# A graph network's last pass: where the border tiles are added and the last statistics are taken

### What does this kernel compute?

```python
# 6250 nodes of 128 features, 100000 edges sorted by dst
edge_index_t = stack([src, dst], axis=1)
x = layernorm(x + attention_gnn(x, edge_attr_16, ...))       # first layer

def L1_gnn(r, e, a):                                         # second layer
    rij = r[a[:, 0]] * e
    rji = r[a[:, 1]] * e
    out = segment_sum(rij, a[:, 1], num_segments=6250)       # by dst
    out = out + segment_sum(rji, a[:, 0], num_segments=6250) # by src
    return out

x = layernorm(x + L1_gnn(x, edge_attr_128, edge_index_t))
```

### Which lines change?

In the last group VectorE makes all three one-hots, one behind the sums in each of quads 0, 1 and 2; they lie in the idle half of `O_c`, in the idle half of `ea_c` and in an idle third of `srow`. Each border quad is added by one operation of 128x512 to four fixed neighbouring blocks of `acc1`. As soon as the seven blocks of a piece have their border sums, `acc2` is added to them and their statistics are taken, within the collecting pass. The statistics lie in the idle end of `share`.

```diff
--- before.py
+++ after.py
@@ -1379,7 +1379,7 @@
         sb = lambda name, shape, dt=F32: ctx.enter_context(nc.sbuf_tensor(name, shape, dt))
         sem = lambda name: ctx.enter_context(nc.semaphore(name))
         S = NODE_STEP
-        stats = sb("stats2", [P, BLOCKS, 6])
+        stats = m.stats2
         sums, gaps, shift, var, dev, low = (sb(n + "2", [P, BLOCKS]) for n in ("sums", "gaps", "shift", "var", "dev", "low"))
         eps = sb("eps2", [P, 1])
         out, OUT0 = m.x1_out, 32
@@ -1422,11 +1422,6 @@
                 link = Chain(dve, chain)
                 link.n = m.norm_links
                 v.memset(eps[:, :], EPS_LN)
-                for lo, hi in PIECES:
-                    link(v.tensor_tensor(y[:, lo:hi, :], y[:, lo:hi, :], m.acc2[:, lo:hi, :], ALU.add))
-                    for b in range(lo, hi):
-                        last = v.bn_stats(stats[:, b, :], y[:, b, :])
-                link(last)
                 spread_of(v, link, stats, sums, gaps, shift, var).then_inc(var_ready, 1)
                 dve.wait_ge(dev_ready, 2)
                 link(v.reciprocal(dev[:, :], dev[:, :]))
@@ -1763,6 +1758,8 @@
         iota_bank = bank[6][:, 0:P]
         ea_bank = bank[7][:, :].rearrange("p (s f) -> p s f", s=QUAD)
         iota = C[:, C_IOTA:C_IOTA + P]
+        stats = m.stats2 = beyond[:, QUAD * (P + SW):QUAD * (P + SW) + 6 * BLOCKS].rearrange("p (b f) -> p b f", b=BLOCKS)
+        border_hot = (O[:, GROUPS % 2], ea[:, (GROUPS - 2) % 2], srow[:, (GROUPS - 3) % 3, :, 0:P])
         FAR, FAR_FROM, FAR_STEP = RES // QUAD, 4, 3
         MAIN = QUADS * GROUPS
         quad_of = lambda t, q: t[:, QUAD * q:QUAD * (q + 1), :]
@@ -1910,15 +1907,21 @@
                 def hot(g):
 
                     k = g % 2
-                    if g >= 2:
+                    into = O[:, k, :, :]
+                    if g <= GROUPS and g >= 2:
                         dve.wait_ge(tot_d, QUADS * (g - 1))
+                    if g == GROUPS + 1:
+                        dve.wait_ge(ea_ready, QUADS * (GROUPS - 1))
+                    if g == GROUPS + 2:
+                        dve.wait_ge(tot_s, by_source(QUADS * (GROUPS - 2) - 1) + 1)
                     if g >= GROUPS:
                         here = m.relR[:, G * (g - GROUPS):G * (g - GROUPS + 1)]
+                        into = border_hot[g - GROUPS]
                     else:
                         v.tensor_tensor(rel[:, k, :], m.dstT[:, G * g:G * (g + 1)], m.baseB[:, G * g:G * (g + 1)], ALU.subtract).then_inc(link_sem, 1)
                         dve.wait_ge(link_sem, g + 2)
                         here = rel[:, k, :]
-                    v.tensor_tensor(O[:, k, :, :], iota_bank.unsqueeze(1).to_broadcast([P, G, P]), here.unsqueeze(2).to_broadcast([P, G, P]), ALU.is_equal).then_inc(O_ready, 1)
+                    v.tensor_tensor(into, iota_bank.unsqueeze(1).to_broadcast([P, G, P]), here.unsqueeze(2).to_broadcast([P, G, P]), ALU.is_equal).then_inc(O_ready, 1)
 
                 def add(acc, block, part, u, done):
 
@@ -1953,11 +1956,20 @@
                 def border_sums(r):
 
                     n = MAIN + r
-                    into = windows(nc, dve, m.wtab, GROUPS, r)
                     dve.wait_ge(tot_d, n + 1)
-                    for u in range(QUAD):
-                        dve.wait_ge(added_d, QUAD * n + u - 1)
-                        add((m.acc1, m.acc2)[u % 2], into[u], bank[n % 3], u, added_d)
+                    if r == 0:
+                        dve.wait_ge(added_d, QUAD * MAIN)
+                    here = m.acc1[:, QUAD * r + 1:QUAD * (r + 1) + 1, :]
+                    v.tensor_tensor(here, here, bank[n % 3][:, :].rearrange("p (b f) -> p b f", b=QUAD), ALU.add).then_inc(added_d, 1)
+
+                def merge_and_norm(link, n, r):
+
+                    here = slice(NODE_STEP * n, NODE_STEP * (n + 1))
+                    dve.wait_ge(added_d, QUAD * MAIN + r + 1)
+                    link(v.tensor_tensor(m.acc1[:, here, :], m.acc1[:, here, :], m.acc2[:, here, :], ALU.add))
+                    for b in range(NODE_STEP * n, NODE_STEP * (n + 1)):
+                        last = v.bn_stats(stats[:, b, :], m.acc1[:, b, :])
+                    return last
 
                 source_lanes(0)
                 hot(0)
@@ -1976,16 +1988,20 @@
                             source_lanes(g + 1)
                             if far_of(g) is not None:
                                 far_source_lanes(far_of(g))
-                        if q == 2:
+                        if q == 2 and g + 1 < GROUPS:
                             hot(g + 1)
+                        if g + 1 == GROUPS and q < RGROUPS:
+                            hot(GROUPS + q)
                 sums(MAIN - 1)
                 dve.wait_ge(added_s, QUAD * (MAIN + FAR))
-                hot(GROUPS + 1)
+                link = Chain(dve, link_sem)
+                link.n = GROUPS + 1
                 for r in range(FAR):
                     border_sums(r)
-                    if r == QUADS - 1:
-                        hot(GROUPS + 2)
-                dve.wait_ge(added_d, QUAD * (MAIN + FAR))
+                    for n in range(NODE_ITERS):
+                        if r == -(-(NODE_STEP * (n + 1) - 1) // QUAD) - 1:
+                            last = merge_and_norm(link, n, r)
+                link(last)
 
             @block.tensor
             def _(pe):
@@ -2014,9 +2030,9 @@
                         pe.wait_ge(O_ready, g + 1)
                     if r == 0:
                         pe.wait_ge(kept, QUAD * MAIN)
-                    pe.wait_ge(added_d, QUAD * (n - 2))
+                    pe.wait_ge(added_d, QUAD * (n - 2) if r < 3 else QUAD * MAIN + r - 2)
                     for u in range(QUAD):
-                        last = nc.tensor.matmul(bank[n % 3][:, u * P:(u + 1) * P], O[:, g % 2, QUAD * (r % QUADS) + u, :],
+                        last = nc.tensor.matmul(bank[n % 3][:, u * P:(u + 1) * P], border_hot[r // QUADS][:, QUAD * (r % QUADS) + u, :],
                                                 last_rows[:, bass.ds(slots[u], 1), :].rearrange("p b f -> p (b f)"), start=True, stop=True)
                     last.then_inc(tot_d, 1)
```

### Where does the old version spend its time?

The page is one execution under the profiler, slowest core; times in us unless marked ns, Lnnn a source line. Parts: engine busy times, 40 slices in busy tenths (PEclk is TensorE's granted clock), DMA queues, the critical chain, the costliest instruction groups (busy, mean ns, idle before and its releaser), DMA issues. The chain is left out here.

```text
span 3430.4 us, 54925 instructions
## 1 busy us (share of the span) xinstructions
PE 1810.0 (53%) x9969; PEld 1671.6 (49%) x9969; DVE 1952.2 (57%) x4934; ACT 1330.9 (39%) x3873; POOL 2360.7 (69%) x2463
## 2 busy tenths in 40 slices
PE   3277777777777734343333333320556555656553
PEld 3276776776677733233233223320455555555553
DVE  6877767777767684222222222220777776777677
ACT  1154444444444631000000000000677777777662
POOL 2777777777767315777777777777577777777771
PEclk8577667677767866665665665665787877777776
DMA  4333333333333136475566655652766666566551
GB/s 117 63 72 74 70 70 70 66 72 68 69 66 64 39 88 180 142 197 161 158 161 170 162 158 161 175 127 60 200 184 182 169 169 179 163 172 170 163 144 49
DMA packets 685049, 430.91 MB, mean 126 GB/s; under 512 B 185620, under 2 KB 643630, under 8 KB 684718
## 3 DMA queue, kind: packets, MB, share of 16 engines
q1 hardware_dynamic: 603666, 255.15, 30.5%
q0 software_dynamic: 78336, 170.81, 18.2%
q10 hardware_dynamic: 2716, 1.37, 0.1%
HBM read 349.12 MB, written 77.99 MB: 125 GB/s over the span
## 5 line engine op out<-in xcount | busy, mean ns | idle before, releaser
L1588 POOL DMA_INDIRECT rows_by_src<-cross,idx_s x784 | 750.8, 958 | 293.3 <-issue 287.8
L798 POOL DMA_INDIRECT ring<-h_rows,src_idx x784 | 756.1, 964 | 272.8 <-issue 234.2
L1475 POOL DMA_INDIRECT share<-x_rows,src_idx x784 | 739.8, 944 | 263.4 <-issue 223.1
L1729 PE MATMUL bank<-acc_odd,OT_s 128*128 x1664 | 358.8, 389 | 695.1 <-DVE OT_s L1699 548.0
L1729 PEld LDWEIGHTS bank<-acc_odd,OT_s 128*128 128x128 f32 x1664 | 319.8, 273 | 734.6 <-issue 721.3
L1926 DVE TENSOR_TENSOR acc<-acc,bank 128x128 f32 x1664 | 464.9, 287 | 203.7 <-issue 118.9
L2000 PE MATMUL bank<-share,O_c 128*128 128x128 f32 x1568 | 307.1, 357 | 474.0 <-DVE share L1970 465.7
L1704 DVE TENSOR_TENSOR cross<-ea_s,bank 128x512 f32<-128x512 f32 x208 | 143.1, 688 | 722.1 <-DMA rows_by_src<-cross,idx_s 652.3
L2000 PEld LDWEIGHTS bank<-share,O_c 128*128 128x128 f32 x1568 | 266.5, 256 | 509.8 <-DVE share L1970 411.1
L1611 ACT COPY cross<-srcT 128x4 f32<-128x4 f32 x196 | 38.0, 197 | 912.1 <-DMA rows_by_src<-cross,idx_s 912.1
L1262 PE MATMUL bank<-ring,O_b 128*128 128x136 f32 x1664 | 341.3, 363 | 94.0 <-DVE ring L1155 85.3
(11 more groups left out here) (301 smaller groups left out, 2574.0 us busy)
## 6 DMA issues: line engine op xcount, KB each, us to landing
srow<-rows_by_src SPq DMA_DIRECT2D x98, 576.0 KB
dstR<-in_dst SPq DMA_DIRECT2D x98, 512.0 KB, 9.4
ea_s<-in_ea SPq DMA_DIRECT2D x98, 512.0 KB, 11.9
ea_c<-in_ea SPq DMA_DIRECT2D x98, 512.0 KB
ring<-h_rows,src_idx POOLq DMA_INDIRECT x784
rows_by_src<-cross,idx_s POOLq DMA_INDIRECT x784, 4.1
share<-x_rows,src_idx POOLq DMA_INDIRECT x784
ef<-in_ea SPq DMA_DIRECT2D x49, 128.0 KB
```

Source lines behind the costliest of these rows:

```text
L798: nc.gpsimd.indirect_dma_start(ring[:, x % RING, s, :], None, m.H, bass.IndirectOffsetOnAxis(ap=at, axis=0)).then_inc(rows_in[x % RING], 16)
L1475: nc.gpsimd.indirect_dma_start(m.got_rows[:, k, s, :], None, m.X1, at).then_inc(m.got[2 * QUADS + QUADS * k + q], 16)
L1588: p.indirect_dma_start(m.S, bass.IndirectOffsetOnAxis(ap=at, axis=0), cross[:, k, s, :], None).then_inc(put[k][q], 16)
L1729: last = nc.tensor.matmul(bank[q][:, u * P:(u + 1) * P], OT[:, k, QUAD * q + u, :], m.x1[:, bass.ds(blocks[u], 1), :].rearrange("p b f -> ...
```

### How long did it take before?

| what | before |
| --- | --- |
| median of 3 runs | 3432.46 us (3431.9 to 3439.92) |
| the profiled execution | 3432.16 us |
| its span | 3430.4 us |
| mean granted clock of TensorE | 0.697 |
| PE busy | 1810.0 us (53%) |
| VectorE (DVE) busy | 1952.2 us (57%) |
| ScalarE (ACT) busy | 1330.9 us (39%) |
| GpSimd (POOL) busy | 2360.7 us (69%) |

### Faster or slower?

Run time stayed within half a per cent, down by 0.46%.

| what | before | after |
| --- | --- | --- |
| median of 10 runs | 3430.58 us (3423.65 to 3439.92) | 3415.76 us (3407.68 to 3423.16) |
| ratio to before | | 0.9954, 95% interval 0.994 to 0.9968 |
| the profiled execution | 3432.16 us | 3415.19 us |
| its span | 3430.4 us | 3413.3 us |
| VectorE busy, operations | 1952.2 us, 4934 | 1947.3 us, 4898 |

By the ratio the kernel is faster by 0.46%, which is 15.8 us of 3430.58 (11.0 to 20.6 us by the interval); the two medians themselves are 14.8 us apart. VectorE's busy time fell by only 4.9 us: the greater part of the gain is not work that went away.

What follows compares the result with a forecast made beforehand. After the last gather's issue only VectorE's order of work was taken to bound the end: 15.3 us less in the stretch (43.0 to 27.7), 2.4 us more in the last group, net 12.9 us less: 3419.5 us, range 3415.5 to 3424.5.

Steps and rivals of the forecast that it cites:

- the last group's chain: Last group on VectorE: product, gap, sums and one-hot in series, 6.3 us a quad; fourth product 2.4 us later.
- the stretch: From the end of the last main sums to the first statistics operation: 27.7 us instead of 43.0, 15.3 us less.
- waits for TensorE: In the stretch: about 1 us for VectorE's waits on TensorE.
- border additions: In the stretch: twelve additions of 128x512 at 0.72 us each with gap, 8.6 us.
- gap of 0.87 us: Last group, VectorE: counted in each quad between 0.69 us of product and 2.35 us of sums.
- The seven merges and the barrier: In the stretch: seven merges with statistics stay on VectorE, 17.5 us; the barrier behind them, 0.6 us.
- TensorE just keeps up, two banks ahead: Border quads: TensorE needs 2.93 to 3.8 us for two, VectorE 3.9 us for two and a merge.
- The way to a slower time: Engines take turns, one-hots delay the last product 6.9 us: stretch 56 us, 3445 us in all; slower 0.02.

### Why the prediction came out as it did: direction and place right, the last group's chain wrong, the stretch too long

Two lengths are used here. The *stretch* runs from the end of the main loop's last sums to the first operation on the statistics. The *last group* runs from VectorE's first product in it (a product multiplies the gathered rows of a quad by the edge features) to the end of those last sums.

**The main cause.** The kernel became faster because VectorE's work behind the last gather was cut and packed almost without idle time into the stretch: 26.1 us instead of 43.0. Of the 16.9 us, 5.5 are work that went away, 4.6 are two one-hots that moved into waits of the last group, and 6.8 are idle time that is gone. Neither the additions by quads nor the merges and statistics between them do it alone. With additions by quads alone, in the kernel before, the stretch was 38.6 us, since VectorE then waited 8.1 us for TensorE. With the changed kernel's merges and statistics put back behind the barrier it was 37.4 us, with 11.0 us of such waits. With the additions put back to single ones at blocks from the table, and the merges left between them, it was 36.7 us. In the changed kernel TensorE's border quads run while VectorE is at merges and statistics, and VectorE is busy for 24.99 of 25.5 us.

**Direction, place and size of the whole.** I predicted 3419.5 us, 12.9 us less, with the gain in this stretch. The medians of ten runs are 3430.58 and 3415.76 us, 14.8 us apart; the ratio is 0.9954 (0.994 to 0.9968), about 15.8 us. The profiled executions show 16.9 us gained in the stretch and 0.3 us more in the last group, 16.6 us net. That is 3.7 us over the forecast, and all of it is cost that did not come: 2.1 us of delay in the last group, 1.0 us of waits for TensorE and 0.6 us of border additions.

**The last group: this step failed.** I said that once the last gather is issued only VectorE's own order of work counts, and had each quad on VectorE take product, gap, sums and one-hot one after another, 6.3 us, and so the last product 2.4 us later. It came 0.3 us later (16.89 us behind the first product instead of 16.58). The quads took 6.02, 5.41 and 5.46 us. Two things were wrong.

First, the last gather sets the last product. With no one-hot at all in the last group, VectorE waited 2.59 us for it and started the fourth product at 16.60 us, and the kernel before already stood at that limit with 16.58 us. In all eight profiled executions this product started 4.0 to 4.5 us behind the start of the last gather's issue. I had taken its start before for VectorE's own time without asking when its data had landed. Even the 0.3 us is not shown to be a price of the one-hots: three other executions with three one-hots had the fourth product at 16.70, 16.59 and 16.48 us.

Second, the gap of 0.87 us between product and sums is not part of every quad. It stands where the product itself had to wait for its gather, as all four did without one-hots; where the product followed a one-hot with its data long landed, there is none: the second product started at 3352.28 and its sums at 3352.88, the third at 3357.69 and 3358.28. A one-hot ahead of the product does not remove the gap by itself: the kernel before has 0.87 us behind its fourth product, which followed a one-hot, and in one execution 0.75 us stood behind a fourth product that did not wait at all. Most of these gaps are put down to issue, and two table reads stand between product and sums in the program. So I read them as the sequencer's reads, which start only when the wait for the gather has ended, and are hidden where VectorE is then still busy with a one-hot; no run isolates that. I had copied a gap into a chain in which it mostly does not arise.

**The stretch: right in kind, 1.6 us too long.** I forecast 27.7 us. The seven merges and the barrier came as forecast. The twelve border additions took 7.7 us, or 8.0 with the short gaps before the merges, not 8.6: two in 1.27 to 1.29 us, so 0.64 each, less than the 0.69 us that one of them lasts, since the next starts before the last has ended. The 1 us that I set aside for waits for TensorE was not needed: no border addition waited.

**"TensorE just keeps up, two banks ahead" held.** I gave TensorE 2.93 to 3.8 us for two border quads. Two took 4.05 us at the start of the stretch, a little more than the 3.8 us that VectorE needs for two quads and a merge (3374.88 to 3378.68); the next three took 5.21 us, which is 3.5 us for two. With its lead, no addition waited. Its mean granted clock was 0.64 in the first of these two pieces, 0.61 in the second, and 1.00 from 3380.5 us on, and no addition waited in any of them. In the run with merges and statistics put back behind the barrier it had a clock of 1.00 all along and was what VectorE waited for all the same, at 1.45 to 1.5 us of matmuls and 0.4 to 0.55 of issue for a quad.

**The way to a slower time** that I named was that both engines take turns and the three one-hots add up, for a stretch of 56 us. The turns do arise, 11.0 us of them, as soon as merges and statistics are taken out from between the additions, and the stretch is 37.4 us then; the delay by one-hots does not, beyond 0.3 us. So this way was a matter of the order of VectorE's work, and the change had the right order.

**What each part is worth in the changed kernel.** Put back by itself, in the stretch: merges and statistics 11.3 us, single additions from the table 10.6 us (the number of operations 2.3, what else comes with them, table reads and waits, 8.3), the second and third one-hot 4.25 us. They add up to 26.2 us where the whole change brought 16.9. As I read it, the first two overlap: the waits for TensorE that come with the one would be filled by the longer additions of the other. So neither sum nor difference of single experiments gives the whole.

**The number of additions** counted for less than single durations say. With each quad added by four operations at fixed blocks, with no wait between them, the stretch grew by 2.3 us only. The Trainium skill, "VectorE: DVE Perf Modes", in its section on the TRN2 errata, says that a single large tile pays the SBUF latency once and many small tiles pay it per tile, and in the same section gives (N + 151) / 0.96 ns for an fp32 addition of N elements, measured at 512 and 2048. The rows of single operations agree at 512, 691 ns by the formula against 0.69 us, and also at 128, 291 against 287 ns. An estimate that adds up single durations by that formula puts twelve quads of four small additions 5.7 us above twelve large ones. The measurement decides, and it is 2.3 us: additions with no wait between them came at 0.21 us apiece (1.65 us for eight) against 0.64 for a large one.

### What carries over to other kernels?

When a stage is a pipeline of two engines, cutting the work of the one that sets the pace brings only what lies between it and the other. Here twelve quads of additions got 13.7 us shorter by VectorE's rows (1.79 to 0.65 us each), and the stretch by 4.4 us. So bring in independent work from behind a barrier to fill the wait that this opens, and place it between the pipeline's steps. When a chain is forecast for a later start, ask of every gap in it what it comes from, since a gap that follows a wait can vanish when the engine comes late and does not wait. And before pricing work that is put in front of an operation, find when that operation's data lands.

### What did the runs show that I had not expected?

- Single additions of 128x128 last 0.28 us each, but eight of them with no wait between them took 1.65 us together, 0.21 us apiece. With each waiting for the one two before it, and blocks from the table, four took 1.15 to 1.18 us, 0.29 each. What stands between additions cost more than the number of them.
- Four additions at blocks from the table have 0.62 us of idle time ahead of them when the quad follows a quad, and none when it follows merges and statistics. At fixed blocks, with no table read, there is none in either place.
- The last gather of the pass took longer to be usable than those ahead of it: with VectorE free, the product began 4.2 us after the last issue had started (3363.79 to 3368.01), against 2.7 us for the quad before (3358.80 to 3361.51). In all eight profiled executions it was 4.0 to 4.5 us. No run here tells why.
- The last group began between 3338.5 and 3352.7 us in eight profiled executions whose programs do the same work up to there, apart from where the statistics' memory lies. This scatter is nearly the size of the change's whole gain; the last group repeated within 0.5 us, and the stretch, where two executions have the same work in it, within 0.1.
